# New orders in steps 0 to 3 of a state-space and mixture-of-experts layer

## The edit

Nothing is added to or taken from the computation; instructions change their places in the programs of ScalarE, VectorE and TensorE, and three waits are adapted. On ScalarE the gelus of expert 2 go ahead of the square of expert 3's weights, the bias rows of expert 1 and the copies of x for sequence 0. On VectorE the first scans go behind expert 0's rows, `gated(0)` goes from step 1 to step 2 and `row_scales(0)` from step 2 to step 3. On TensorE `mixed(0)` goes to the end of step 1, with `weight_squares(3)` between the halves of `fc2(1)`; `out_proj(0)` goes to step 2 and `row_sums(0)` to step 3.

```diff
--- before.py
+++ after.py
@@ -621,26 +621,33 @@
             act.wait_ge(gates_known, 1)
             bias_rows(0)
             for e in range(E):
-                if e % 2 == 1 and e < E - 1:
+                if e in (3, 5):
                     copy_x(e // 2)
-                if e == 2:
-                    copy_s(0)
                 if e + 1 < E:
                     gelus(e + 1)
                 if e == 0:
                     for j in (8, 9):
                         first_tap(j)
+                if e == 1:
+                    square_w1(3)
+                    copy_x(0)
+                if e == 2:
+                    square_g(0)
                 if e + 2 < E:
                     high_w1(e + 2)
+                if e == 2:
+                    copy_s(0)
                 if e == 0:
                     for j in range(3, NX):
                         conv_silu(j)
                     A.activation(nothing[:, 1:2], nothing[:, 0:1], ACT.Gelu)
-                if e + 3 < E:
+                if e == 1:
+                    bias_rows(1)
+                if 1 <= e and e + 3 < E:
                     square_w1(e + 3)
-                if e + 1 < E:
+                if 1 <= e and e + 1 < E:
                     bias_rows(e + 1)
-                if e % 2 == 1 and e < E - 1:
+                if e in (3, 5):
                     square_g(e // 2)
             copy_x(SEQS - 1)
             A.activation(nothing[:, 1:2], nothing[:, 0:1], ACT.Silu)
@@ -989,26 +996,27 @@
                 b = e // 2
                 if e % 2 == 1 and e < E - 1:
                     finish_mix(b)
+                if e == 2:
+                    gated(0)
                 if e + 2 < E:
                     scales(e + 2)
-                if e % 2 == 1 and e < E - 1:
+                if e in (3, 5):
                     gated(b)
-                if e % 2 == 0 and e:
-                    row_scales(b - 1)
+                if e in (3, 4, 6):
+                    row_scales((e - 2) // 2)
                 if e == 0:
                     convolve([8, 9])
-                    scan_mix(0)
+                if e == 2:
+                    scan_mix(1)
                 if e + 2 < E:
                     low_w1(e + 2)
                 if e == E - 1:
                     finish_mix(b)
-                if e % 2 == 1 and e < E - 1:
-                    sum_heads(b)
+                if e in (2, 3, 5):
+                    sum_heads((e - 1) // 2)
                 expert_rows(e)
-                if e % 2 == 1 and b + 2 < SEQS:
-                    scan_mix(b + 1)
-                if e == E - 2:
-                    scan_mix(b)
+                if e in (0, 3, 6):
+                    scan_mix((e + 1) // 2)
             gated(SEQS - 1)
             sum_heads(SEQS - 1)
             row_scales(SEQS - 1)
@@ -1166,7 +1174,8 @@
                     pe.wait_ge(conv_ready, NX)
                 else:
                     pe.wait_ge(mix_ready, 2 * b)
-                    pe.wait_ge(sums_taken, b)
+                    if b >= 2:
+                        pe.wait_ge(sums_taken, b)
                 T.matmul(bank[CB_BANK][:, 0:SEQ], bc[0:STATE, b * SEQ:b * SEQ + P], c_low[:, now],
                          start=True, stop=True)
                 T.matmul(bank[CB_BANK][:, SEQ:SEQ + P], bc[0:STATE, later], c_low[:, later],
@@ -1205,7 +1214,7 @@
 
             def row_sums(b):
                 pe.wait_ge(gsum_ready, b + 1)
-                pe.wait_ge(mix_ready, 2 * b + 2)
+                pe.wait_ge(mix_ready, 2 * max(b, 1) + 2)
                 for c in range(2):
                     T.matmul(ROW_SUMS[:, 2 * b + c:2 * b + c + 1], gsum[:, c * P:(c + 1) * P], ones[:, 0:1],
                              start=True, stop=True).then_inc(rows_summed, 1)
@@ -1238,22 +1247,28 @@
             for e in range(E):
                 if e + 1 < E:
                     fc1(e + 1, range(CH))
-                    if e + 2 < E:
+                    if e + 2 < E and e != 1:
                         weight_squares(e + 2)
-                    if e % 2 == 0 and e:
+                    if e in (4, 6):
                         row_sums(e // 2 - 1)
                     fc1(e + 1, range(CH, FT))
                 if e == 0:
                     for j in (8, 9):
                         project("x", j)
-                if e % 2 == 1 and e < E - 1:
+                if e == 2:
+                    out_proj(0)
+                if e == 3:
+                    row_sums(0)
+                if e in (3, 5):
                     mixed(e // 2)
-                for h in range(CH):
-                    fc2(e, h)
+                fc2(e, 0)
+                if e == 1:
+                    weight_squares(3)
+                fc2(e, 1)
                 if e % 2 == 0:
                     channels(e // 2)
-                elif e == 1:
-                    out_proj(0)
+                if e == 1:
+                    mixed(0)
             mixed(SEQS - 1)
             out_proj(1)
             row_sums(SEQS - 1)
```

## The program it belongs to

```python
xn = _layernorm(x)
s = _L0_attn_ref(xn, ...)     # in-projection, causal conv, silu, scan, gate, rms norm, out-projection
g = _silu(_L0_ffn_ref(xn, ...))
return x + s * g
...
# in _L0_attn_ref
y = Y + x * D[None, None, :, None]
g = y * jax.nn.silu(z)
y = g * lax.rsqrt(jnp.mean(g * g, axis=-1, keepdims=True) + EPS) * norm_w
return y @ W_out.T
...
# in _L0_ffn_ref, for each expert
h = gelu(disp @ fc1_w + fc1_b)
eo = h @ fc2_w + fc2_b
```

## Baseline

| what | value |
|---|---|
| median of 3 runs | 191.4 us (191.37 to 194.98) |
| the profiled execution's own time / its span | 192.97 us / 191.5 us |
| TensorE (PE) busy | 181.3 us, 95% of the span |
| VectorE (DVE) / ScalarE (ACT) busy | 121.9 / 120.2 us |
| chain that ended last: PE / ACT / DVE | 76% / 11% / 7% |
| VectorE's first eight scans (L896, L898) | 65.93 to 69.62 us |
| VectorE's `low_w1(2)` (L843), right behind them | 69.54 to 71.87 us |
| ScalarE: square, bias rows, copies ahead of the gelus of expert 2 | 72.30 to 77.13 us |
| granted clock of TensorE from 72.4 to 75.0 us | 0.50 |

### Profiler output for the unedited kernel

One profiled execution on the slowest core, in us unless ns is written; L12 is line 12 of the kernel. 1 busy time (PEld: TensorE's weight loads), 2 busy tenths in 40 slices (PEclk: granted clock), 3 DMA queues, 4 the chain that ended last, 5 costly groups with the idle time before them and its releaser, 6 DMA issues.

```text
span 191.5 us, 3023 instructions
## 1 busy us (share of the span) xinstructions
PE 181.3 (95%) x1053; PEld 144.0 (75%) x1053; DVE 121.9 (64%) x315; ACT 120.2 (63%) x210; POOL 62.2 (32%) x70
## 2 busy tenths in 40 slices
PE   6999999998999978899999999999999999999992
PEld 6866455447585856788888898898898898889781
DVE  0950889969992996087735509796518641484694
ACT  2433998779984989991388599179398073150240
POOL 6395000564124005008408601830600240506040
PEclk9969999999999996999999999999999999999999
DMA  4899997147892017985991997699290460222536
GB/s 159 293 412 402 373 330 237 34 115 291 218 245 52 21 27 253 248 185 178 317 140 33 309 258 138 226 311 192 90 265 19 138 132 3 27 28 27 137 119 210
DMA packets 30542, 34.43 MB, mean 180 GB/s; under 512 B 9688, under 2 KB 26560, under 8 KB 30528
## 3 DMA queue, kind: packets, MB, share of 16 engines
q1 hardware_dynamic: 26592, 29.78, 51.6%
q0 software_dynamic: 3072, 4.14, 12.2%
q10 hardware_dynamic: 864, 0.33, 0.8%
HBM read 26.94 MB, written 5.26 MB: 168 GB/s over the span
## 4 chain that ended last, share of the span: by engine, by line
PE 76%; ACT 11%; DVE 7%; DMA 2%; issue 2%; ACTq 0%; DVEq 0%
PE bank L1157 25%; PE bank L1143 20%; PE bank L1072 17%; PE bank L1189 3%; DMA x_sb<-x 2%; ACT xc L543 2%; PE bank L1202 2%; PE bank L1036 2%; PE bank L1190 2%; DVE w L966 2%; PE bank L1180 2%; ACT xn_t L587 1%; ACT w1s L511 1%; PE bank L1170 1%; PE bank L1210 1%
## 5 line engine op out<-in xcount | busy, mean ns | idle before, releaser
L1157 PE MATMUL bank<-w,hid 128*128 128x256 f32 x256 | 56.6, 379 | 0.0
L1157 PEld LDWEIGHTS bank<-w,hid 128*128 128x128 f32 x256 | 48.1, 190 | 6.7 <-issue 0.5
L1143 PE MATMUL bank<-slots_t,w1s 128*128 128x256 f16 x384 | 46.3, 278 | 3.7 <-DVE eo L940 1.8
L1143 PEld LDWEIGHTS bank<-slots_t,w1s 128*128 128x128 f16 x384 | 37.9, 101 | 10.7 <-issue 3.7
L576 ACT ACTIVATE hid<-bank,b,fc_back 128x256 f32<-128x256 f32 x64 | 33.8, 580 | 13.8 <-PE bank L1143 11.4
L462 POOL DMA_INDIRECT moe_rows<-eo,row_i x16 | 25.5, 1592 | 52.3 <-DVE eo L940 49.3
L441 POOL DMA_INDIRECT slots<-xn_rows,gather_i x16 | 22.0, 1374 | 52.2 <-DMA slots_t<-slots 37.7
L1072 PE MATMUL bank<-xn_t,win 128*128 128x512 f32 x72 | 33.8, 619 | 0.0
L1072 PEld LDWEIGHTS bank<-xn_t,win 128*128 128x128 f32 x72 | 13.8, 200 | 15.4 <-issue 15.4
L858 DVE SCALAR_TENSOR_TENSOR conv<-bank,taps,conv 128x510 f32<-128x510 f32 (+2 forms) x30 | 21.6, 743 | 4.3 <-ACT conv L536 3.8
L843 DVE SCALAR_TENSOR_TENSOR w1s<-w,to_half,w1s 128x2048 f16<-128x2048 f32 x8 | 18.8, 2345 | 5.2 <-ACT w1s L511 5.2
(11 more groups left out here) (177 smaller groups left out, 209.1 us busy)
## 6 DMA issues: line engine op xcount, KB each, us to landing
w<-fc_w SPq DMA_DIRECT2D x16, 1024.0 KB, 6.9
decays<-decay_rows SPq DMA_DIRECT2D x4, 512.0 KB, 7.3
x_sb<-x SPq DMA_DIRECT2D x2, 512.0 KB, 5.3
moe_rows<-eo SPq DMA_DIRECT2D x2, 512.0 KB, 13.8
b<-fc_b SPq DMA_DIRECT2D x8, 128.0 KB, 9.8
xn_rows<-xh SPq DMA_DIRECT2D x2, 512.0 KB, 7.5
w<-x SPq DMA_DIRECT2D x1, 1024.0 KB, 5.3
w<-moe_rows SPq DMA_DIRECT2D x4, 256.0 KB, 3.6
```

Source lines behind the costliest of these rows:

```text
L1143: last = T.matmul(dst, w1s[:, e % 2, a, k, f * P:(f + 1) * P], slots_t[:, e % 2, b, k, :], start=(k == 0 and (a, b) == PRODUCTS[0]), stop= ...
L1157: last = T.matmul(dst, hid[:, e % 2, f, rows], w2[:, e % 3, f, :], start=(f == 0), stop=(f == FT - 1))
```

## Expected

The prediction took TensorE as the bound from 45 us on, except for waits in step 1: 191.4 us, less 4.3 us of those, plus 1.0 us of new wait in step 3, gives 188.1 us, range 186.6 to 190.2.

## Measured

New time over old: 0.984, so faster.

| | before | after |
|---|---|---|
| median of 6 runs | 191.38 us (191.33 to 194.98) | 188.16 us (188.11 to 190.22) |
| the profiled execution's own time / its span | 192.97 / 191.5 us | 189.98 / 188.5 us |
| TensorE busy | 181.3 us | 178.3 us |
| gelus of expert 2 begin (ScalarE) | 76.99 us | 72.42 us |
| TensorE ends the hidden layer of expert 2 | 80.44 us | 75.95 us |

The ratio after to before is 0.984, with a 95% interval of 0.980 to 0.989: 1.6% faster. Executions of either kernel come in groups some 1.8 us apart (191.35 and 193.05 before, 188.15 and 190.0 after), and both profiled ones are of an upper group, with a granted clock of 0.66 from 10 to 15 us, where the change does nothing; so the profiles may be held against each other (3.0 us) and the medians against each other (3.2 us).

What follows compares the result with a forecast made beforehand.

Steps and rivals of the forecast that it cites:

- 4.3 us can go in step 1: TensorE, expert 0's second product to expert 2's hidden layer: 48 matmuls need some 5.5 of 9.85 us; both wait causes go.
- The sum: Whole kernel: 191.4 - 4.3 + 1.0 = 188.1 us, about 1.7% less.
- the gelus can start behind the table load: ScalarE, expert 2: gelus start behind the table load's dummy, which ends at 72.39, instead of at 77.
- the fifth tile hardly waits: TensorE, expert 2's hidden layer: the fifth tile wants its bank near 73.2, so with early gelus it hardly waits.
- the split of expert 3's weights and the rows behind it end just as TensorE asks for them: VectorE: expert 3's split and rows end near 85.5, just as TensorE needs them; no gain lost, no margin.
- the way to 193 us: Strongest slower case: expert 3's slots or split come 2 to 3 us late, TensorE's clock halves again; 193 us.
- 1.0 us of new wait in step 3: VectorE, between gating and weight split: row scales add 2.3 us against 1.2 us of slack; some 1.0 us wait left.

## Review

### Why the prediction came out where it did

**The main cause.** The kernel went from 191.38 to 188.16 us because TensorE no longer stands still in step 1. Expert 2's hidden layer ends at 75.95 instead of 80.44 us, since ScalarE begins its gelus at 72.42 instead of 76.99. That VectorE writes expert 0's rows earlier, ahead of the first scans, is the second condition for it. Some 1.2 us are given back at a new wait in step 3. With square, bias rows and copies put back ahead of the gelus, and all else as changed, the kernel took 196.25 us; with the scans alone moved in the old kernel it took 191.61 us, no different from before.

**That 4.3 us can go in step 1.** The size held: 4.5 us went. The prediction named two causes together, late rows on VectorE (1.81 us of wait, then a reduced clock) and late gelus on ScalarE, and did not say which of them set the end. They do not add up; in the kernel before only the gelus set the end. Its chain of waits (start, length, what) shows it:

```profile
72.30 1.62 ACT w1s L505
...
74.29 0.80 ACT eo L596 x2
75.09 2.05 ACT xn_t L587 x8
77.14 0.47 ACT hid L576
77.60 0.05 issue
77.65 2.79 PE bank L1143 x24
```

The 1.81 us of idle TensorE and the slow clock that followed are not on it: the other 24 matmuls began at 77.65 behind the gelus, at full clock, 0.73 us after TensorE was through with the first 24, slow clock and all. Hence the old kernel with only its rows earlier gained nothing (191.61 us). Once the gelus are early, the rows are the limit: with the scans put back in the changed kernel the same 1.81 us of wait returned, and an execution with full clock took 190.19 us, 2.0 more than 188.15. The sum was right since the change removes both.

**That the gelus can start behind the table load, and the fifth tile hardly waits.** They started at 72.42 (72.39 forecast), and the 48 matmuls ran without a gap. The Trainium skill, in "PSUM — Partial Sum Buffer", section "Engine vs sequencer instructions", calls the queues of ScalarE and VectorE strict first-in-first-out; the traces agree, as the gelus came out at 76.99 or 72.42 by their place in the program. The load took 1.28 us, as in the Trainium skill's "ScalarE: Activation LUTs", section "What ACT_TABLE_LOAD costs"; the drain of about 1.38 us that the section adds to a switch does not appear here, where the load began 0.02 us behind the last silu and the next instruction 0.01 us behind the load.

**That the split of expert 3's weights and the rows behind it end just as TensorE asks for them.** The rows, those of expert 1, ended at 85.56; TensorE began expert 3's hidden layer at 85.54 with the bank that the first of the two had freed, and did not wait. This is the thinnest place of the new order.

**That the slots of expert 3, turned by DMA, may land late (the way to 193 us).** They did not. SyncE issued the two transposes at 74.5 and 76.4, and they landed 8.5 and 7.1 us after issue, by about 83.5, some 2 us ahead of their first use:

```profile
L325 SPq DMA_TRANSPOSE slots_t<-slots x2: 1861/2312/2764, 74.5 to 76.4; - x2
...
DMA to landing us min/median/max: 7.1/7.8/8.5
```

In the kernel before, the same two were issued at 75.1 and 77.7 and took 10.0 and 7.8 us, to about 85.5. A likely reason, not tested: the next weights (1 MB, 4.9 us to landing in both kernels) were issued at 68.4 instead of 71.9, and so landed at about 73.3, ahead of the transposes' issue, instead of 76.8, while the first of them was under way.

**That the row scales cost 1.0 us of new wait in step 3.** This term was sized a little short. The wait is 1.21 us. VectorE needed 2.4 us for the twelve small steps, and had about 1.2 us of slack; the prediction's own figures, 2.3 us of work and 1.2 us of slack, give 1.1 and not 1.0. That the row scales alone make the wait was shown: put behind expert 3's rows, they left none, and the kernel took 186.99 us.

**The sum.** Forecast were 188.1 us as 191.4 - 4.3 + 1.0. In the profiles the gain is 4.5 us at the end of expert 2's hidden layer. Some 0.2 us of it go at once: the matmuls on the squares of expert 3's weights, which TensorE did ahead of its second wait before, at no cost, now stand between the halves of expert 1's product (0.12 us), and the halves take 7.02 instead of 6.91 us. Expert 4's hidden layer begins 4.7 us earlier, but 0.45 of that is the row sums, which now come later; that of expert 5 begins 3.1 us earlier, behind the new wait, and the end comes 3.0 us earlier (3.2 in the medians). So both terms came out 0.2 us larger than forecast and cancel, and the 0.2 us for squares and halves had no term in the sum; that the total meets the forecast within 0.1 us is partly luck.

### What to carry to other kernels

When one engine waits twice in a stage, for two others, find which release comes last: here the chain of waits named it, and taking away the earlier wait alone (the rows, 1.81 us) bought nothing until the later one went too. An order is worth changing where work that no one needs soon (square, bias, copies, scans) stands in an engine's program ahead of work that frees a bank. Then follow the moved pieces to their new place: 2.4 us of small steps on an engine with 1.2 us of slack put 1.2 us back on the path, and one place further on they were free.

### What the runs showed of the hardware

An idle stretch of the same length did not always lower TensorE's clock. In the kernel before, 1.81 us of waiting were followed by a granted clock of 0.50 (1.2 GHz) from 72.4 to 75.0; in the changed kernel with the scans put back, 1.81 us of waiting at the same point of the program were followed by 1.00. With 4.45 us of waiting the clock was 0.81 on average in the wait and 0.51 over the 5.2 us behind it, so that the slow clock added 2.5 us to the wait (24 matmuls in 5.26 instead of 2.79 us). The Trainium skill, in "TensorE: Matmul & The Clock Gate", section "What's actually happening", has the throttled state as the default, which activity lifts; the low clock behind idle stretches agrees with it. Why the same wait left the clock at 1.00 in the other run stays open.

A slow clock cost nothing where TensorE waited for the gelus anyway. Of 19 executions of the kernel before, ten took 191.3 to 191.7 us, six of them with a mean clock of 0.991 and four with 1.00. The likely place of the lower clock in those six is behind the wait for the rows, since its fall from 10 to 15 us goes with some 1.7 us more.

The lower clock from 10 to 15 us also came and went: 0.66 in the profiled executions before and after, 1.00 in the one with the scans put back, where TensorE began expert 0's second product at 60.06 instead of 61.77. The changed kernel's runs with a mean clock of 1.00 had spans of 186.6 to 186.7 us, those with 0.991 spans of 188.5 to 188.7 us.
